# Attention block on one core: q and k of the projections from seven products of summed halves, and the last layer norms scaled by VectorE

**Trace summary.** How to read it: one execution, slowest core, us unless ns; L and a number is a source line. 1 busy time by engine, 2 the same in 40 slices (tenths; PEclk the granted TensorE clock), 3 DMA queues, 4 the chain that set the end, 5 groups by cost and what they waited for, 6 DMA issues and landing times.

```text
span 3507.4 us, 108218 instructions
## 1 busy us (share of the span) xinstructions
PE 3310.2 (94%) x45280; PEld 2461.7 (70%) x45280; DVE 2720.6 (78%) x3653; ACT 2052.3 (59%) x3460; POOL 1758.3 (50%) x1401
## 2 busy tenths in 40 slices
PE   8999999999997989999999999999999999999997
PEld 6888888888885666666666666666666666666665
DVE  3333333333334999999999999999999999999996
ACT  1000000000002778888888888888888888888884
POOL 0200000000001457768777687776877778777665
PEclk9999999999998999999999999999999999999999
DMA  5644444444443555656556665565656656566553
GB/s 156 189 120 117 135 125 119 119 140 119 117 136 98 154 149 170 180 172 180 173 170 180 172 181 171 170 182 172 178 173 170 181 173 176 173 168 184 163 143 113
DMA packets 385360, 548.85 MB, mean 156 GB/s; under 512 B 194176, under 2 KB 194176, under 8 KB 384896
## 3 DMA queue, kind: packets, MB, share of 16 engines
q1 hardware_dynamic: 384896, 542.35, 53.7%
HBM read 407.38 MB, written 134.74 MB: 155 GB/s over the span
## 4 chain that ended last, share of the span: by engine, by line
DVE 54%; issue 12%; PE 2%; POOL 1%; ACT 0%; DMA 0%; DVEq 0%; POOLq 0%; ACTq 0%
DVE prob_t L960 23%; DVE prob_first L950 16%; DVE prob_second L950 14%; PE score L744 1%; DVE neg_max L950 1%; DVE inv_t L968 0%; PE mixed L760 0%; PE mixed L776 0%; POOL prob_second L729 0%; ACT prob_first L840 0%; DMA att<-in_L_gnn_Wo_dram 0%; PE score L815 0%; POOL inv_std L727 0%; POOL neg_mean L724 0%; POOL qk_part L685 0%
## 5 line engine op out<-in xcount | busy, mean ns | idle before, releaser
L744 PE MATMUL score<-qk_part 64*128 64x512 f32 x6144 | 857.0, 410 | 161.3 <-DVE neg_max L950 156.5
L760 PE MATMUL mixed<-prob_t,v_block 32*64 32x256 f32 x32768 | 982.4, 379 | 3.1 <-issue 2.4
L760 PEld LDWEIGHTS mixed<-prob_t,v_block 32*64 32x64 f32 x32768 | 711.2, 131 | 239.0 <-issue 134.3
L744 PEld LDWEIGHTS score<-qk_part 64*128 64x128 f32 x6144 | 561.8, 186 | 448.4 <-DVE neg_max L950 287.6
L840 ACT ACTIVATE prob_first<-prob_first,neg_max 128x1024 f32<-128x1024 f32 x512 | 585.6, 1144 | 279.4 <-DVE neg_max L950 277.7
L960 DVE STREAM_TRANSPOSE prob_t<-prob_second 128x1024 f32<-128x1024 f32 x512 | 650.3, 1270 | 0.0
L950 DVE CUSTOM_DVE_ANT_0 prob_second<-score,mask 128x1024 f32<-128x1024 f32 x512 | 639.7, 1249 | 0.0
L960 DVE STREAM_TRANSPOSE prob_t<-prob_first 128x1024 f32<-128x1024 f32 x512 | 631.3, 1233 | 4.4 <-ACT prob_first L840 4.3
L950 DVE CUSTOM_DVE_ANT_0 prob_first<-score,mask 128x1024 f32<-128x1024 f32 x512 | 621.9, 1215 | 9.1 <-PE score L744 9.1
L840 ACT ACTIVATE prob_second<-prob_second,neg_max 128x1024 f32<-128x1024 f32 x512 | 586.3, 1145 | 1.6
L258 ACT ACTIVATE xt_hi<-x_raw 128x2048 fp32r<-128x2048 f32 x32 | 61.3, 1916 | 887.9 <-DMA x_raw<-in_x_t_dram 887.9
(11 more groups left out here) (79 smaller groups left out, 4028.8 us busy)
## 6 DMA issues: line engine op xcount, KB each, us to landing
v_block<-v_all SPq DMA_DIRECT2D x1024, 96.0 KB, 2.4
qk_all<-out_qk SPq DMA_DIRECT2D x256, 256.0 KB, 2.4
adj_in<-in_adj_dram SPq DMA_DIRECT2D x128, 512.0 KB, 5.2
qk_part<-qk_all SPq DMA_DIRECT2D x256, 256.0 KB, 4.0
x_raw<-in_x_t_dram SPq DMA_DIRECT2D x32, 1024.0 KB, 7.4
v_all<-out_v SPq DMA_DIRECT2D x512, 64.0 KB, 1.7
qk_part<-qk_all SPq DMA_DIRECT2D x256, 128.0 KB, 3.1
v_block<-v_all SPq DMA_DIRECT2D x512, 64.0 KB, 2.8
```

The costliest lines, as they stand in the source:

```text
L744: last = nc.tensor.matmul(score[e][:, cols], q_part[rows, u % 2, a, s * P:(s + 1) * P], k_part[rows, u % 2, c, cols], start=n == 0, stop=n ...
L760: last = nc.tensor.matmul(mixed[cols, i, 0:QT * BLK], v_block[rows, 2 * j + odd, :], prob_t[rows, u % 2, 2 * j + odd, :, :, :] .rearrange( ...
```

**Old kernel.**

| | us |
|---|---|
| median of three runs | 3509.9 |
| the profiled execution, its own time | 3509.16 |
| its span | 3507.4 |
| TensorE busy | 3310.2 (94%) |
| VectorE busy | 2720.6 (78%) |
| ScalarE busy | 2052.3 (59%) |
| GpSimd busy | 1758.3 (50%) |
| mean granted TensorE clock | 0.994 of full speed |

**Task.**

```python
q = (x @ Wq + bq).reshape(bs, n, 8, 64)      # k, v alike
logits = einsum('bqhd,bkhd->bhqk', q, k) / 8
attn = softmax(where(adj > 0, logits, -1e9))
out = relu(einsum('bhqk,bkhd->bqhd', attn, v).reshape(bs, n, 512) @ Wo + bo)
result = layernorm(x + out)                  # over the last axis, eps 1e-5
```

**Modification.**

**Seven products.** With W cut into four 256 x 256 blocks A11 to A22 (output half by inner half) and x into four 256 x 512 blocks B11 to B22 (inner half by column half), q or k of one batch is eight block products. The new `project` makes it from seven (the Winograd form of Strassen's scheme): M1 to M7 of the operands A11, A12, A22, S1 to S4 (sums of blocks of W) with B11, B21, B22, T1 to T4 (sums of blocks of x). A product M has four tiles of 128 x 512 (q and k, two chunks each), each of three terms by two slices: six matmuls. v is made as before, in two steps V0 and V1 of four tiles with 12 matmuls. TensorE's order per batch is M1, M2, M6, V0, M7, M5, M4, M3, V1.

**Banks.** Steps use four banks each, by turns; a tile waits for the same tile of two steps ago to be read.

**Reading.** ScalarE copies M1 to `u2`. VectorE reads the other steps: M2 adds `u2` and the bias into `out_qk` (4 instructions), M6 and M7 add to running sums `u2` and `u3` (4 each), M5 does two instructions per tile, M4 and M3 one, V0 and V1 one. `out_qk` has one slot for each j of the four tiles, used by M2, M5, M4 and M3 in turn: each waits for the store of the step before.

**Sums of x.** VectorE makes T1 to T4 of each batch (one, two, one and three instructions of 128 x 1024) into two slots that lie in the unused half of `mask`. T4 is made after V0 has been read; T2 of the next batch after M3 has been read, T3 and T1 after V1.

**High and low parts of x.** There are eight items per batch, 128 x 1024 each. ScalarE makes the high part, GpSimd now the low part (`low_x`). They go into a ring of five. `x_raw` holds one batch: SyncE issues the next two loads when all eight low parts of the batch are made, and it stands at them ahead of the stores of M5.

**Weights.** VectorE sums the blocks of Wq and Wk; 14 high and 14 low parts of 128 x 512 are made before the first sum of x; only then is Wv loaded.

**Other.** The loops over batches are written out. In the tail GpSimd makes only eps and the power, and VectorE scales the tile, one tile later in its order (`end_finish`).

```diff
+    B11, B21, T2, T3, T1, T4, B22, B12 = X_ITEMS = range(8)
+    X_RING = 5
...
+        def load_x(b, n):
+            if b:
+                sp.wait_ge(x_lo_done, b * len(X_ITEMS))
...
-                for n in range(ITEMS):
-                    if n == 1 and par == 0:
-                        load_x(r, 1)
-                    if n == 1 and par == 1:
-                        load_x(r + 1, 0)
...
-                    store(r, par, n)
...
+            sp.wait_ge(w_lo_done, 2 * len(W_ORDER))
+            sp.dma_start(w_raw[0][:, :, :], wv.rearrange("(k p) n -> p k n", p=P)).then_inc(w_in[2], 16)
+            for b in range(BATCH):
+                store_qk(b, STEP_M2)
+                store_v(b, STEP_V0)
+                if b + 1 < BATCH:
+                    load_x(b + 1, 0)
+                    load_x(b + 1, 1)
...
+                for step in (STEP_M5, STEP_M4, STEP_M3):
+                    store_qk(b, step)
...
+                store_v(b, STEP_V1)
...
+            def low_x(b, item):
+                at = place(b, item)
+                pool.wait_ge(x_hi_done, b * len(X_ITEMS) + item + 1)
+                whole = x_block(*X_BLOCK[item]) if item in X_BLOCK else x_sum(item)
+                nc.gpsimd.tensor_tensor(x_lo[:, at, :, :], whole, x_hi[:, at, :, :].bitcast(F32), ALU.subtract
+                                        ).then_inc(x_lo_done, 1)
...
+                    pe.wait_ge(x_lo_done, b * len(X_ITEMS) + NEWEST[step] + 1)
+                    to = bank[(b * STEPS + step) % 2 * TILES:]
+                    for j in range(TILES):
+                        before = b * STEPS + step - 2
+                        emptied(pe, before // STEPS, before % STEPS, j)
+                        if step in PRODUCT:
...
+                            terms = [(i, l, k) for i, l in TERMS for k in range(2)]
...
+            for b in range(BATCH):
+                for j in range(TILES):
+                    copy_m1(b, j)
+                high_x(b, T3)
...
+                for item in (T1, T4, B22, B12):
+                    high_x(b, item)
+                if b + 1 < BATCH:
+                    for item in (B11, B21, T2):
+                        high_x(b + 1, item)
...
+                    dve.wait_ge(qk_out[j], 16 * stores_before(b, step))
+                    emptied(dve, b, STEP_M5 if step == STEP_M3 else STEP_M7, j)
...
+            for b in range(BATCH):
+                sum_x(b, T3)
+                sum_x(b, T1)
...
+                for step in DVE_STEPS:
+                    for j in range(TILES):
+                        empty(b, step, j)
+                    if step == STEP_V0:
+                        sum_x(b, T4)
+                    if step == STEP_M3 and b + 1 < BATCH:
+                        sum_x(b + 1, T2)
...
-                nc.gpsimd.tensor_scalar(neg_mean[:, :], end_mean_var[:, o % ENDS, 0:1], -1.0, None,
-                                        ALU.mult).then_inc(end_var, 1)
...
-                nc.gpsimd.tensor_scalar(end_z[:, o % ENDS, :], end_z[:, o % ENDS, :], neg_mean[:, :], inv_std[:, :],
-                                        ALU.add, ALU.mult).then_inc(end_finished, 1)
...
+            def end_finish(o):
+                zo = end_z[:, o % ENDS, :]
+                dve.wait_ge(end_std, o + 1)
+                nc.vector.tensor_scalar(zo, zo, end_mean_var[:, o % ENDS, 0:1], end_inv_std[:, o % ENDS:o % ENDS + 1],
+                                        ALU.subtract, ALU.mult).then_inc(end_finished, 1)
...
+                if o:
+                    end_finish(o - 1)
```

More of the change, by code:

```diff
@@ L92, in project, with filled_at @@
         block = ctx.enter_context(nc.Block())
[L94 to L113, removed]
+        def filled_at(b, step, j):
+            return (b * STEPS + step) * TILES + j + 1
@@ new lines, in summed_at, with w_block, w_sum @@
+        def summed_at(b, item):
+            return b * sum(SUMS.values()) + sum(n for i, n in SUMS.items() if i <= item)
+        def w_block(which, out, k):
+            return w_raw[which][:, 2 * k:2 * k + 2, out * 2 * P:(out + 1) * 2 * P]
+        W_BLOCK = {A11: (0, 0), A12: (0, 1), A22: (1, 1)}
+        def w_sum(which, c):
+            n = W_SUMS.index(c)
+            flat = t_sum if which else u2[:, :, :].rearrange("p j n -> p (j n)")
+            return flat[:, n * HALF:(n + 1) * HALF].rearrange("p (k n) -> p k n", k=2)
@@ L115, in _, with x_sum, w_source, stores_before @@
+        def x_sum(item):
+            n = X_SUMS.index(item) % 2
+            return t_sum[:, n * N:(n + 1) * N].rearrange("p (k n) -> p k n", k=2)
+        def w_source(which, c):
+            return w_block(which, *W_BLOCK[c]) if c in W_BLOCK else w_sum(which, c)
+        def stores_before(b, step):
+            return b * TILES + {STEP_M2: 0, STEP_M5: 1, STEP_M4: 2, STEP_M3: 3}[step]
         @block.sync
         def _(sp):
[L117 to L143, removed]
+            def load_x(b, n):
+                if b:
+                    sp.wait_ge(x_lo_done, b * len(X_ITEMS))
+                cols = slice(n * HALF, (n + 1) * HALF)
+                sp.dma_start(x_raw[:, :, cols], xt[one(b), :, cols].rearrange("o (k p) n -> p (o k) n", p=P)
+                             ).then_inc(x_in[n], 16)
@@ L186, in _ @@
[L186 to L195, removed]
+            sp.dma_start(w_raw[0][:, :, :], wq.rearrange("(k p) n -> p k n", p=P)).then_inc(w_in[0], 16)
+            load_x(0, 0)
+            sp.dma_start(w_raw[1][:, :, :], wk.rearrange("(k p) n -> p k n", p=P)).then_inc(w_in[1], 16)
@@ L210, in _, with make_mask @@
+            def make_mask(n):
                 m = mask[:, 0, n, :]
@@ L224, in _ @@
         def _(pe):
[L225 to L230, removed]
-            x, w = (xt_hi, xt_lo), (w_hi, w_lo)
-            def batch(r, par):
-                for n in range(ITEMS):
-                    half, qk, tile = kind(n)
-                    if n % PER_HALF == 0:
-                        until(pe, x_split, r, 2 * ROUND, 2 * par + half + 1)
-                    if r is 0 and par == 0 and half == 0 and n in (0, PAIRS, QK_ITEMS):
-                        pe.wait_ge(w_lo_done, 1 + n // PAIRS)
-                    until(pe, emptied, r, ROUND * ITEMS, par * ITEMS + n - BANKS + 1)
-                    out = bank[n % BANKS][:, :]
-                    if qk:
-                        which, pair = qk
-                        product(out, lambda i, j, k: (w[i][:, which, k, pair * P:(pair + 1) * P],
-                                                      x[j][:, par, k, half * HALF:(half + 1) * HALF]))
-                    else:
-                        product(out, lambda i, j, k: (x[i][:, par, k, tile * P:(tile + 1) * P], w[j][:, 2, k, :]))
```

348 lines of the change are left out of this document (233 added, 115 removed).

**Predicted.** TensorE was taken to bound the projections, VectorE the attention. From 3509.16 us, -89.6 (matmuls) + 15 (waits) + 4 (start) - 3 (tail) gave 3435.6, stated as 3436 us; range 3416 to 3470.

**After the run.** New time over old: 0.982, so faster.

After the change the median is **3449.7 us** (3448.23 to 3451.65, four runs) against 3511.1 for the kernel before (3509.59 to 3514.45, four runs): ratio 0.982, 95% interval 0.981 to 0.984, faster by 61 us. The prediction said 3436, range 3416 to 3470. The profiled execution took 3451.08 us, its span is 3449.0: 58.4 less than before. I split the span at three marks that both traces have. The first is where the stream of matmuls would have begun at full pace: before, at 19.6, as in the prediction; after, 16.8 us (M1, M2, M6) ahead of the first matmul of V0.

The account below looks back on a forecast made before the run.

Parts of the forecast that it names:

- Term 1: Projections: 264 instead of 288 matmuls per batch at an unchanged pace of 0.2333 us each, -89.6 us.
- Term 2: Before V1: TensorE waits about 1.0 us per batch for M5's stores held behind x loads, +15 us over 15 batches.
- Rival 3: Projections: each wait is followed by a slow item, 2.4 us more for each of 15, total 3472 us; chance 0.05.
- Term 3: Start: first V0 matmul at 35 to 40 us, its chain ending in Wv's load and low part; +4 us, bounds -1 to +8.
- Term 4: Tail: scaling moves from GpSimd to VectorE, which becomes the chain; -3 us, bounds 1 and 4.5 saved.
- Rival 1: Before V1: stores pass the loads or GpSimd is quicker, so TensorE never waits, total 3421 us; chance 0.20.
- Rival 2: Before V1: the four stores of M5 land together, wait 2.9 us per batch, total 3465 us; chance 0.12.
- Rival 4: Projections: VectorE's readings lock out GpSimd's low parts, wait 8.5 us per batch, total 3549 us, slower than before; chance 0.06.

Follow-up runs that it names:

- run 1: Changed kernel with the next x loads and the q and k loads issued behind the stores of M5 instead of ahead: 3418.9 us, ratio 0.9735.
- run 4: Changed kernel with only the q and k loads of the last two batches moved behind M4's stores, x loads staying: 3444.3 us, ratio 0.9803.
- run 8: Changed kernel with loads behind M5's stores and, in the first batch, B21's high part made ahead of the second S2: 3418.1 us, ratio 0.9741.
- run 6: Changed kernel with its tail undone, so GpSimd negates the mean and scales as before: 3450.2 us, ratio 0.9831.
- run 3: Changed kernel with GpSimd making the attention mask one low part earlier, ahead of B12's, in batches 2 to 9: 3477.7 us, ratio 0.9904.

**Why the prediction was right or wrong.**

**Term 1 was right.** Products and v steps keep the pace of 0.2333 us: run 1 loses nothing against 16 x 61.6. The 518 cycles that the Trainium skill (TensorE: Matmul & The Clock Gate, Back-to-back issue gap) gives for 512 columns, for a matmul taken by itself, are an estimate of 216 ns and would have put a batch at 57 us; the trace, with 61.6, disagrees, as in the earlier trace rows.

**Term 2 had the right chain and was mis-sized: 30.7 instead of 15.** Each link is in the timeline: loads issued at 40.9 of the batch (predicted 41.0), first store landed at 50.9 (50.6), M4 read by 51.7 (51.4), V1 at 51.9. The total came out inside the 3425 to 3451 that the prediction gives for a wait of 0.3 to 2 us, but at its edge: a batch lost 2.05 us on average, of which the gap itself is 1.52. Three things made it double.

- The wait itself: a mean gap of 1.37 in the fourteen ordinary batches instead of 1.0. In the batch shown the landing took 10.0 from the loads' issue instead of 9.6, and 0.14 us pass from VectorE's reading to TensorE's start, which I had left out. A difference of long chains turns 4% of a landing into 40% of the result. The fifteen gaps sum to 22.9 us; the last matmul before each ends about 0.16 later than the next could have begun at the pace, which the gap leaves out: 25.3.
- One step was missed. I had taken the queue to be alike in all fifteen batches; in the last but one the loads of q and k stand in it too: a gap of 3.65. Run 4 shows it.
- Rival 3, which I had set against the rest as a case of its own, happened in two of the fifteen batches: about 1.6 and 2.8 us of half speed, which makes 29.7 of the 30.7. I had argued that a wait of 1 us is short; but a mean is not a bound, and these were the waits of 1.9 and 3.65.

**Term 3 was right in size, by another path than the one I gave V0**: +2.7 for +4, V0 at 39.12 in the predicted 35 to 40. The timeline: TensorE waits 5.18 us for B21 (predicted 4), and M2 and M6 take 13.5 us for 11.2, at a clock of 0.50 from 25 to 29 (predicted 2.4 lost).

```profile
21.59 3.99 POOL L265 TENSOR_TENSOR x_lo<-x_raw,x_hi 128x1024 fp32r<-128x1024 f32 x1 [8.88 <-ACT x_hi L338]
22.10 0.68 DVE L393 SCALAR_TENSOR_TENSOR w_lo<-u,w_hi 128x512 fp32r<-128x512 f32 x1
...
25.64 1.22 PE L305 MATMUL bank<-x_hi,w_hi 128*128 128x512 f32 x2 [5.18 <-POOL x_lo L265]
```

The link that I had wrong is the load of Wv and its low part at the end of V0's chain. That low part was ready at 37.2, and V0 follows M6 without a gap: what it waited for is B21 and the half clock behind it, which I had named only beside the chain. So the 35 to 40 was met partly by luck. Once B21 is early V0 still starts at 38.6, behind the low part of T2 and M6 at half clock (run 8).

```profile
33.75 3.42 DVE L470 TENSOR_TENSOR wv_lo<-u,wv_hi 128x2048 fp32r<-128x2048 f32 x1 [0.99 <-ACT wv_hi L367]
```

**Term 4 was too small by 1.5**: -4.5, the far end of its bounds. The scaling takes 0.52 us on VectorE, where I had taken 0.7 between 0.18 and 0.75. VectorE is the chain, as forecast, with a tile every 1.98 us where I had 2.35: in the timeline of the last tiles its rows follow one another without idle time, and GpSimd waits for it.

```profile
3442.57 0.18 DVE L1156 BATCH_NORM_AGGREGATE end_mean_var<-stats 128x2 f32<-128x6 f32 x1
3442.67 0.52 DVE L1141 TENSOR_SCALAR prob_second<-prob_second,end_mean_var,end_inv_std 128x512 f32<-128x512 f32 x1
3442.84 0.42 POOL L860 TENSOR_SCALAR var_eps<-end_mean_var 128x1 f32<-128x1 f32 x1 [0.61 <-DVE end_mean_var L1156]
3443.10 0.69 DVE L1152 TENSOR_TENSOR prob_second<-prob_second,mask 128x512 f32<-128x512 f32 x1
3443.35 0.86 POOL L865 TENSOR_TENSOR end_inv_std<-var_eps,half_power 128x1 f32<-128x1 f32 x1
```

**The rivals.** Rival 1 (3421) is what the kernel could have been: run 1 with its loads one step later gives 3418.9. Rival 2 fell: all four stores of M5 land 9.0 to 9.1 us after their own issue, so the three behind add next to nothing to the first; it took 0.6 more than the single store of the earlier trace rows. Rival 4 fell: beside the readings of M7 and M5 the low parts take 2.42 and 2 x 2.39. At the start something like it happens: the low part of B21 takes 3.99 while VectorE makes low parts of W, whose two operands both lie in SBUF, and VectorE pays too: T2's first sum, which began beside that low part, took 3.25 instead of 1.22.

```profile
23.42 3.25 DVE L405 TENSOR_TENSOR mask<-x_raw 128x1024 f32<-128x1024 f32 x1
```

The Trainium skill (SBUF — State Buffer, Who interferes with whom) has the rule that a VectorE instruction with two SBUF inputs contends with a GpSimd instruction that reads SBUF, and one with at most one SBUF input does not, outside VectorE's two-port modes. The rows agree: 2.42 and 2.39 beside the readings, 3.99 beside the low parts of W.

The 2.3 us more in the attention need not be an effect of the change: they lie within the scatter of that stretch in ten traces (run 6).

**What to carry to other kernels.**

Where a load that must wait stands in a queue ahead of stores that are due, the stores inherit its wait and land later behind it (9.0 us instead of 2.4 here): put the load behind the next stores, if its data have that long. Here that saved 31 us for a move of eight lines. Where a forecast is a small difference of two long chains, write down its dispersion too, and go through every pass of the loop for what is not in the common one. A tail of 4.5 us is read from its own rows; the total of one run scatters as much.

**What the hardware showed that I had not expected.**

- How long TensorE had stood still did not by itself tell whether it came back at half clock: behind gaps of 1.83 (run 4) and 1.90 us (the changed kernel) the granted clock fell to 0.50, behind gaps of 1.91, 3.03 and 3.37 in run 3 it stayed at 1.00. What else decides is open.
- The power of 128 x 1 on GpSimd took 0.86 us (median of eight) beside VectorE's additions in the tail; the last one, with VectorE idle, took 0.57, as in the earlier trace rows.
- The contention at the start went both ways: GpSimd's low part took 3.99 us instead of 2.40, VectorE's sum beside it 3.25 instead of 1.22.
- A store behind 2 MB of loads landed in 9.0 us, behind none in 2.4. Behind 1 MB, with another 1 MB issued right after the stores, it was still 7.4 to 8.0.
